# Embedding-bag sums by counting: gathered rows added side by side, three groups to a burst, an earlier start of counting

## What was changed

The gathered portions are taken table by table. A portion is added elementwise to an accumulator of five rows a sample (`g_acc`), the first two portions of a table with each other, and once a table the five are reduced, straight to the place where the result is wanted. The buffer of a table's first portion is therefore released with that of its second. The memset of all raw buffers' last 32 partitions goes from DVE to POOL, cut to the columns that no load fills in some partition, and the loads of the first four pieces don't wait for it; the memset of the gathered sums is dropped. Four groups are counted ahead of the first MLP and two behind each of its four products. A burst counts three groups and then accumulates rows in that proportion (22, 23, 22, 23, 8), so a slot has five bursts in place of seven.

```diff
     NCNT = 3
+    NB = -(-NG // NCNT)
+    BURST = [min(NCNT * b, NG) * ROWS // NG for b in range(NB + 1)]
...
     RAW, SMALL = 10, 9
+    TAIL = PIECE.index(LAST)
...
     GN = NSLOT * GJ
-    NSUM = G * BAG // GJ
+    NSTEP = BAG // GJ
+    NSUM = G * NSTEP
...
         g_buf = [g_rows[:, i * GN * E:(i + 1) * GN * E].rearrange("p (s j e) -> p s j e", s=NSLOT, j=GJ) for i in range(NGB)]
-        g_sum = sb("gathered_sum", [P, NSLOT, E], fp32)
+        g_acc = sb("gathered_added", [P, NSLOT, GJ, E], fp32)
...
 
+        def adds_until(n):
+            g, step = divmod(n, NSTEP)
+            return g * (NSTEP - 1) + max(step, 1)
...
 
             load_index(0)
+            sp.dma_start(g_row[:, :], gather_index[:, :]).then_inc(g_idx_loaded, 16)
             with nc.allow_non_contiguous_dma(reason="bias columns, once"):
...
-                sp.dma_start(g_row[:, :], gather_index[:, :]).then_inc(g_idx_loaded, 16)
...
                     sp.dma_start(dst, src).then_inc(dense_loaded, 16)
-            sp.wait_ge(tails_zero, 1)
             for c in range(NC):
+                if c == TAIL:
+                    sp.wait_ge(tails_zero, RAW)
                 load_piece(c)
             load_index(1)
...
-            sp.wait_ge(g_summed, NSUM)
+            sp.wait_ge(g_added, adds_until(NSUM - 1))
...
                                     base=0, pattern=[[-1, P]], channel_multiplier=1).then_inc(constants, 1)
+            pool.wait_ge(constants, 3)
+            for n in range(RAW):
+                c = n % NC
+                w = 0 if c >= TAIL else (PIECE[c + 1] - PIECE[c]) * E
+                nc.gpsimd.memset(raw[n][P - 32:P, w:], 0.0).then_inc(tails_zero, 1)
+                pool.wait_ge(tails_zero, n + 1)
             pool.wait_ge(rows_ready, G)
             for n in range(NSUM):
-                step, g = divmod(n, G)
+                g, step = divmod(n, NSTEP)
                 if n >= NGB:
-                    pool.wait_ge(g_summed, n - NGB + 1)
+                    pool.wait_ge(g_added, adds_until(n - NGB))
                 for x in range(GN):
                     s, j = divmod(x, GJ)
                     c = (g * NSLOT + s) * BAG + step * GJ + j
@@ -310,15 +327,26 @@
                 dve.wait_ge(rest_ready, n + 1)
                 nc.vector.tensor_tensor(last, left, second, ALU.subtract).then_inc(table_split, 1)
 
-            def sum_gathered(n):
-                m, i = divmod(n, 2)
+            def add_gathered(n):
+                g, step = divmod(n, NSTEP)
+                if step == 0:
+                    return
                 dve.wait_ge(gathered[n % NGB], (n // NGB + 1) * (16 * GN))
-                dve.wait_ge(g_added, n + 1)
-                nc.vector.tensor_reduce(g_sum[:, :, :], g_buf[n % NGB][:, :, :, :].rearrange("p s j e -> p s e j"),
-                                        AX.X, ALU.add).then_inc(g_summed, 1)
-                dve.wait_ge(g_summed, n + 1)
-                pooled = g_pool[:, m % (G // 2), :].rearrange("p (s i e) -> p s i e", s=NSLOT, i=2)[:, :, i, :]
-                nc.vector.tensor_tensor(pooled, pooled, g_sum[:, :, :], ALU.add).then_inc(g_added, 1)
+                if step == 1:
+                    dve.wait_ge(gathered[(n - 1) % NGB], ((n - 1) // NGB + 1) * (16 * GN))
+                    if g >= 1:
+                        dve.wait_ge(g_summed, g)
+                    before = g_buf[(n - 1) % NGB]
+                else:
+                    dve.wait_ge(g_added, adds_until(n) - 1)
+                    before = g_acc
+                nc.vector.tensor_tensor(g_acc[:, :, :, :], before[:, :, :, :], g_buf[n % NGB][:, :, :, :], ALU.add
+                                        ).then_inc(g_added, 1)
+                if step == NSTEP - 1:
+                    dve.wait_ge(g_added, adds_until(n))
+                    pooled = g_pool[:, g // 2, :].rearrange("p (s i e) -> p s i e", s=NSLOT, i=2)[:, :, g % 2, :]
+                    nc.vector.tensor_reduce(pooled, g_acc[:, :, :, :].rearrange("p s j e -> p s e j"), AX.X, ALU.add
+                                            ).then_inc(g_summed, 1)
...
                         if (k, p) in SUM_AT and 1 <= t <= NSUM // 2:
-                            sum_gathered(2 * (t - 1) + SUM_AT.index((k, p)))
+                            add_gathered(2 * (t - 1) + SUM_AT.index((k, p)))
...
 
-            nc.vector.memset(raw_all[P - 32:P, :], 0.0).then_inc(tails_zero, 1)
-            nc.vector.memset(g_pool[:, :, :], 0.0).then_inc(g_added, 1)
...
 
+            for n in range(4):
+                copy_counts(0, n)
             act.wait_ge(dense_loaded, 6 * 16)
             for m in range(KH):
-                if m == KH - 1:
-                    for n in range(2):
-                        copy_counts(0, n)
                 relu(h_d[:, m, :], ps_acc[m % 2][:, :], b_d1[:, m:m + 1], m + 1)
-            for n in range(2, 3 + KH):
+                for n in range(4 + 2 * m, 6 + 2 * m):
+                    copy_counts(0, n)
+            for n in range(4 + 2 * KH, NG):
                 copy_counts(0, n)
             relu(dense_x[:, :], ps_acc[KH % 2][0:E, :], b_d2[:, :], KH + 1)
-            for n in range(3 + KH, NG):
-                copy_counts(0, n)
...
 
-            def accumulate(t, k, c):
+            def accumulate(t, k, b):
                 cnt = counts[k % 2][:, :].rearrange("p (l b) -> p l b", b=SLOT)
-                part = parts_of(t * NC + c)
-                if k == 0:
-                    pe.wait_ge(table_split, t * NC + c + 1)
-                if c == 0:
+                if b == 0:
                     if k == 0 and t >= 2:
                         pe.wait_ge(joined, t - 1)
                     pe.wait_ge(counts_ready, t * GT + (k + 1) * NG)
-                for l in range(PIECE[c], PIECE[c + 1]):
+                for l in range(BURST[b], BURST[b + 1]):
+                    c = sum(l >= x for x in PIECE[1:])
+                    part = parts_of(t * NC + c)
+                    if k == 0 and l in (PIECE[c], BURST[b]):
+                        pe.wait_ge(table_split, t * NC + c + 1)
                     for x in range(3):
                         n = 3 * l + x
                         h = n % 2 * HALF
@@ -451,15 +477,15 @@
                         last = nc.tensor.matmul(ps_acc[t % 2][h:h + HALF, k * SLOT:(k + 1) * SLOT],
                                                 part[x][:, w:w + E], cnt[:, l, :],
                                                 start=(n < 2), stop=(n >= 3 * ROWS - 2))
-                if c == NC - 1:
-                    last.then_inc(slot_done, 1)
-                elif k == NSLOT - 1:
-                    last.then_inc(piece_used, 1)
+                    if l == ROWS - 1:
+                        last.then_inc(slot_done, 1)
+                    elif k == NSLOT - 1 and l == PIECE[c + 1] - 1:
+                        last.then_inc(piece_used, 1)
...
                     pe.wait_ge(constants, 3)
-                    pe.wait_ge(g_added, NSUM + 1)
+                    pe.wait_ge(g_summed, G)
...
 
+            for n in range(4):
+                count_group(0, n)
             pe.wait_ge(layer1_loaded, 2 * 16)
             for m in range(KH):
-                if m == KH - 1:
-                    for n in range(2):
-                        count_group(0, n)
                 if m >= 2:
                     pe.wait_ge(mlp_used, m - 1)
                 product(ps_acc[m % 2][:, :], [(w_d1[:, k, m * P:(m + 1) * P], xT[:, k, :]) for k in range(KD)])
-            for n in range(2, 4):
-                count_group(0, n)
+                for n in range(4 + 2 * m, 6 + 2 * m):
+                    count_group(0, n)
             pe.wait_ge(dense_loaded, 6 * 16)
             pe.wait_ge(mlp_used, KH)
-            for k in range(KH):
-                product(ps_acc[KH % 2][0:E, :], [(w_d2[:, k, :], h_d[:, k, :])], start=(k == 0), stop=(k == KH - 1))
-                count_group(0, 4 + k)
-            for n in range(4 + KH, NG):
+            product(ps_acc[KH % 2][0:E, :], [(w_d2[:, k, :], h_d[:, k, :]) for k in range(KH)])
+            for n in range(4 + 2 * KH, NG):
                 count_group(0, n)
             pe.wait_ge(mlp_used, KH + 1)
             for t in range(T):
                 for k in range(NSLOT):
-                    for c in range(NC):
-                        for g in range(2 * c, min(2 * c + 2, NG)):
+                    for b in range(NB):
+                        for g in range(NCNT * b, min(NCNT * b + NCNT, NG)):
                             n = (k + 1) * NG + g
                             if n < GT:
                                 count_group(t, n)
                             elif t < T - 1:
                                 count_group(t + 1, n - GT)
-                        accumulate(t, k, c)
+                        accumulate(t, k, b)
```

More of the change, by code:

```diff
@@ L163, in embedding_bag_mlp_program @@
         gathered = [sem(f"gathered{i}") for i in range(NGB)]
-        g_summed = sem("gathered_rows_summed")
-        g_added = sem("gather_added")
```

(2 more changed lines are left out.)

## The program it belongs to

```python
def _mlp(x, w1, b1, w2, b2):
    h = jax.nn.relu(x @ w1.T + b1)
    return jax.nn.relu(h @ w2.T + b2)
dense_x = _mlp(dense_features, d_w1, d_b1, d_w2, d_b2)        # (512, 512) -> (512, 64)
pooled = jax.vmap(lambda tbl, idx: jnp.take(tbl, idx, axis=0).sum(axis=1))(emb_tables, sparse_features)
emb_x = jnp.transpose(pooled, (1, 0, 2)).reshape(512, -1)     # 26 tables x 64
features = jnp.concatenate([dense_x, emb_x], axis=1)
logits = _mlp(features, o_w1, o_b1, o_w2, o_b2)               # (512, 1)
```

## Where the time went without the edit

| | |
|---|---|
| time, median of 3 runs | 1349.93 us (1348.29 to 1351.59) |
| the profiled execution's time | 1351.51 us |
| its span in the profile | 1349.6 us |
| mean granted clock of PE | 0.982 of full speed |
| PE busy | 1239.1 us (92%) |
| DVE busy | 1239.8 us (92%) |
| ACT busy | 1066.3 us (79%) |
| POOL busy | 918.0 us (68%) |
| gathered sums, first and last start | 119.6 and 1218.7 us |
| chain that ended last | DVE 46%, PE 43%, issue 9% |

### Profiler output for the unedited kernel

The page is one execution under the profiler, slowest core; times in us unless marked ns, Lnnn a source line. Parts: engine busy times, 40 slices in busy tenths (PEclk is TensorE's granted clock), DMA queues, the critical chain, the costliest instruction groups (busy, mean ns, idle before and its releaser), DMA issues.

```text
span 1349.6 us, 80068 instructions
## 1 busy us (share of the span) xinstructions
PE 1239.1 (92%) x37304; PEld 1068.9 (79%) x37304; DVE 1239.8 (92%) x1716; ACT 1066.3 (79%) x1177; POOL 918.0 (68%) x807
## 2 busy tenths in 40 slices
PE   6899898999999999899898998999989999898998
PEld 2788787888888789788787888888878888787943
DVE  6999998999999999999999999999999999999500
ACT  3789787888888879798897888988879888887801
POOL 4873778777777777777777777777777877730000
PEclk9899999999999999899999999999999999999999
DMA  6232424324243232433324243232432424325020
GB/s 198 64 85 56 107 66 108 89 75 99 53 133 80 72 85 75 105 76 106 85 67 111 69 107 85 75 99 66 120 85 68 93 69 123 86 62 159 6 77 1
DMA packets 60104, 116.11 MB, mean 86 GB/s; under 512 B 19073, under 2 KB 21889, under 8 KB 59776
## 3 DMA queue, kind: packets, MB, share of 16 engines
q1 hardware_dynamic: 34176, 84.73, 21.6%
q0 software_dynamic: 25600, 26.27, 10.6%
HBM read 108.30 MB, written 2.62 MB: 82 GB/s over the span
## 4 chain that ended last, share of the span: by engine, by line
DVE 46%; PE 43%; issue 9%; ACT 1%; DMA 1%; SPq 0%; DVEq 0%
DVE onehots L294 29%; PE ps_pooled L451 27%; PE ps_counts L432 11%; DVE table_rest L309 7%; DVE gathered_sum L317 5%; PE ps_counts L469 4%; DVE table_last_part L311 2%; PE ps_pooled L469 2%; ACT counts L379 1%; DVE lo_twice L279 1%; DVE pooled_stage L329 1%; DMA counts<-d_w1T 1%; DVE gathered_pooled L321 0%; DVE hi_twice L276 0%; DVE quotient L273 0%
## 5 line engine op out<-in xcount | busy, mean ns | idle before, releaser
L379 ACT ACTIVATE counts<-ps_counts 128x980 bf16<-128x980 f32 (+1 forms) x1144 | 1045.5, 984 | 196.1 <-PE ps_counts L432 178.3
L263 POOL DMA_INDIRECT gathered_rows<-tables,gather_row x800 | 917.1, 1146 | 276.1 <-issue 242.9
L451 PE MATMUL ps_pooled<-counts,table_rest 128*64 128x128 bf16 x8624 | 854.2, 223 | 12.6 <-issue 12.4
L451 PE MATMUL ps_pooled<-counts,table_raw 128*64 128x128 bf16 x8624 | 833.3, 223 | 18.7 <-issue 16.1
L451 PE MATMUL ps_pooled<-counts,table_last_part 128*64 128x128 bf16 x8624 | 818.3, 221 | 8.1 <-issue 7.8
L451 PEld LDWEIGHTS ps_pooled<-counts,table_raw 128*64 128x64 bf16 x8624 | 724.0, 111 | 70.1 <-issue 16.9
L451 PEld LDWEIGHTS ps_pooled<-counts,table_rest 128*64 128x64 bf16 x8624 | 744.9, 111 | 14.8 <-issue 14.6
L451 PEld LDWEIGHTS ps_pooled<-counts,table_last_part 128*64 128x64 bf16 x8624 | 740.7, 112 | 13.1 <-issue 12.8
L294 DVE TENSOR_TENSOR onehots<-hi_twice,ramp 128x1280 bf16<-128x1280 bf16 (+1 forms) x616 | 468.7, 761 | 22.7 <-PE ps_counts L432 22.4
L432 PE MATMUL ps_counts<-onehots 50*128 50x98 bf16 x11264 | 374.4, 206 | 55.8 <-DVE onehots L294 27.1
L294 DVE TENSOR_TENSOR onehots<-lo_twice,ramp 128x980 bf16<-128x980 bf16 (+1 forms) x616 | 380.5, 618 | 0.0
(11 more groups left out here) (31 smaller groups left out, 111.9 us busy)
## 6 DMA issues: line engine op xcount, KB each, us to landing
table_raw<-tables SPq DMA_DIRECT2D x88, 448.0 KB
table_raw<-tables SPq DMA_DIRECT2D x44, 416.0 KB
gathered_rows<-tables,gather_row POOLq DMA_INDIRECT x800
table_raw<-tables SPq DMA_DIRECT2D x22, 336.0 KB
index<-bag_index SPq DMA_DIRECT2D x22, 128.0 KB
table_raw<-tables SPq DMA_DIRECT2D x44, 60.0 KB
pooled_spill<-pooled_stage SPq DMA_DIRECT2D x10, 256.0 KB
counts<-pooled_spill SPq DMA_DIRECT2D x1, 2560.0 KB, 10.6
```

The lines of the kernel that those rows point to most:

```text
L263: nc.gpsimd.indirect_dma_start(g_buf[n % NGB][:, s, j, :], None, tables.rearrange("t v e -> (t v) e"), bass.IndirectOffsetOnAxis(g_row[:, ...
L379: nc.scalar.activation(out, src, ACT.Copy).then_inc(counts_ready, 1)
L451: last = nc.tensor.matmul(ps_acc[t % 2][h:h + HALF, k * SLOT:(k + 1) * SLOT], part[x][:, w:w + E], cnt[:, l, :], start=(n < 2), stop=(n >= ...
```

## Timing with the edit

Change in run time: +1.3%.

The kernel became slower: 1368.53 us (median of 4, 1365.76 to 1371.99) against 1350.48 us, a ratio of 1.0134 (95% interval 1.0105 to 1.0163). The profiled execution has a span of 1369.8 us, 20.2 us more than before. DVE's busy time fell as meant, from 1239.8 to 1188.5 us; POOL's rose from 918.0 to 950.3 us.

What follows compares the result with a forecast made beforehand. DVE set the pace in the middle, but POOL's gathers would take over, leaving some 17 us of DVE's 52; shorter bursts in the last table add 2 to 4. So 1350 - 17 - 3 = 1330 us, range 1312 to 1343 us.

Steps and rivals of the forecast that it cites:

- the bursts: Last table, where neither POOL nor DVE is the pace: shorter bursts gain 2 to 4 us.
- the end of POOL's gathers: End of the table phase: 37 portions x 28.9 us end at about 1195 us, 1200 with some hindrance by two-input adds.
- DVE's relief: Table phase: 40 x 2.9 = 116 us of DVE work becomes 64, about 2.6 us less per table, 52 in all.
- POOL takes over the pace: Table phase: POOL's gathers, 57.7 us a table, set the pace; last add by 1202 instead of 1218.7; some 17 us remain.
- the forecast allowed 5: POOL's gathers: some hindrance by the longer two-input adds moves their end from about 1195 to 1200 us.
- POOL's first buffers: Start of the table phase: they come free only with the second sum's place, estimated at 124 us after an earlier start.
- matter little: Table phase: five bursts mean four fewer PE switches per slot, of little worth while PE isn't the pace.
- The rival of the prediction: Adds hold POOL up 1 us each and three-group bursts make PE wait for ScalarE's copies: 1356 us; chance of slower 0.04.

## Looking back

### Why the prediction was wrong

The forecast was 1330 us, the measured time 1368.5 us. The main cause of the slower kernel: the change put two new limits under the table phase, each of which alone makes the kernel slower than before (1350 us). All four kernels here have the earlier start, which alone takes 5 us off:

| us | seven bursts of two groups | five bursts of three groups |
|---|---|---|
| sums reduced as before (the old sums) | 1344.7 | 1368.8 |
| gathered rows added side by side | 1362.1 | 1368.5 (the change) |

Bursts of three cost 24.2 us, the adds 17.4 us, and both together 23.9: they don't add up; each limit hides a part of the other. Two steps of the prediction failed: the bursts, which it put at a gain of 2 to 4 us, and the end of POOL's gathers, which it put 31 us too early. Either alone leads out of its range.

- **DVE's relief, "about 2.6 us less per table or 52 us": the mechanism was right, the worth was not.** An add took 1.485 us as estimated, and DVE's busy time fell by 51.3 us, the memset at the start included. But DVE's time was the pace only as long as POOL and PE were quicker. With half the gathers left out and the seven bursts put back, so that neither limit acts, the kernel took 1312.4 us, 32 us less than with the old sums and seven bursts. There PE had become the pace, with 71% of the chain.
- **"POOL takes over the pace": right, but mis-sized.** The last add was forecast by 1202 us and came at 1232.9. Two terms were short. A two-input fp32 add holds a gather up for most of its own length (2.28 us beside an add, 1.01 us next to it, 0.95 us under the old reduce). Counted in the trace, the gathers that adds overlapped took 40.4 us longer in all than 1.01 us each, about 1.2 us for each of the 34 adds that met one; those beside the old reduces and their small adds took 11.7 us longer. So the 800 gathers took 27.7 us more; the forecast allowed 5. And POOL's first buffers came free at 131 us, not at 124 (122 in the kernel before). Together that is about the 36 us by which the last gather moved. Putting just the first add one place earlier took 8 us off the time (1360.4 us), which shows that POOL's end counted.
- **Bursts of three "matter little" while PE isn't the pace, and bring 2 to 4 us at the end: here the mechanism failed, and not only the size.** The step counted saved switches between counting and accumulating, and never asked what a longer burst does to the engines around it. Bursts of three cost 24.2 us with the old sums, where DVE and not PE had most of the chain of work that ended last (59% with seven bursts), and 24.9 us with half the gathers left out (1337.3 against 1312.4 us). Nor did they gain at the end: from the start of the last sum to the end of the span it took 134.4 us with bursts of three and 134.5 us with seven, both with the old sums. Up to 841 us of the changed kernel no gathered row was waited for, and the tables still took 56.8 us each, hardly less than the 57.3 us before (once a table DVE joins the two halves of its sums; the first and the fourteenth of these joins start at 103.64 and 841.60 us now, and started at 105.93 and 850.26 us).
- **The rival of the prediction named the right pair and the wrong wait.** It had adds that hinder POOL, and bursts that make PE wait for ScalarE's copies. That wait grew only from 3.2 to 5.5 us. What grew is PE's idle time for which the profile names no releaser: 60.1 us before, 89.6 us after. In two pairs that differ by the bursts alone it rises with them (45.5 to 84.4 us with the old sums, and 47.8 to 84.3 us with half the gathers left out), and DVE's wait for PE's counts to release one-hot buffers rises with it (21.3 to 39.9, and 38.6 to 62.3 us).

What in the longer bursts makes these waits is not settled. Two candidates are left.

The first is PE's supply of instructions. The DMA records of the traces have 296 packets of 16 KB on the instruction queue, some 4.2 us apart. Between 100 and 1200 us, all 41 idle stretches of PE of over 0.6 us without a named releaser ended 1.2 to 1.8 us after the landing of such a packet, with half the gathers left out and bursts of three, and so did all 25 with seven; in the kernel before it was 35 of 35. Of the stretches of that length put to other releasers 5 of 9 did in that pair, and 2 of 17 in the kernel before. So PE most likely waits for instructions there, and 1.6 times as often with bursts of three. The Trainium skill, "Runtime: NRT & Kernel Launch", section "Instruction fetch mechanics", says that instructions are refilled in 16 KiB blocks and that the cost of crossing from one to the next is mostly hidden. The packets agree with the size, and most of them with the second: with half the gathers left out and bursts of three, such a stretch followed 41 of 262 landings. Why longer bursts meet more of them no run here shows.

The second stands in the kernel: the one-hots are made in chunks of two groups, so with bursts of three two of a slot's seven chunks (the second and the fifth) are used up only in the next burst, and their buffers come free later. DVE's waits for the buffers of these two rose from 5.5 to 19.3 us with half the gathers left out, and from 4.5 to 12.2 us with the old sums, by the traces. That is a part of the rise in its waits. No run tried longer bursts that end with a chunk.

The granted clock explains little of it. Over all runs its mean was lower with bursts of three (0.985 against 0.990 with half the gathers left out, 0.975 against 0.986 with the old sums), so a part of the 24 us may come with it. But in the two profiled executions with half the gathers left out, 23 us apart in time, PE's clock was at the lower of its two levels for the same 30.6 us between 100 and 1240 us. With the old sums, the executions at clocks of 0.977 to 0.981 are still 17 to 22 us apart.

### What to carry to other kernels

A chain of waits names the limit that came last, not the one behind it: here POOL had 64% of the chain, and putting the old sums back, which shortened POOL's gathers again, gained nothing (1368.8 against 1368.5 us), since a second limit stood at the same time. When a change has several parts, undo each alone and both together before giving one of them the blame. An engine that isn't the pace can still delay the one that is: bursts of three on PE cost 24.2 us where DVE led. When an engine is relieved, look first at the engines whose work per table comes close behind, and at what the replacement instruction does to an engine that runs beside it. And a fixed place in an in-order queue is a schedule for another engine as well: one add 13 us earlier moved the end of 740 gathers.

### What was unexpected of the hardware

A two-input fp32 add on DVE of 1.48 us stretched an indirect DMA's issue on POOL from 1.01 to 2.28 us, while a one-input fp32 reduce of 2.44 us left it at 0.94 to 0.95 us; beside nothing but the two-input table splits a gather of the kernel before took 1.23 us on average. The Trainium skill, "SBUF — State Buffer", section "Who interferes with whom", says that a DVE instruction with two SBUF inputs contends with a GpSimd instruction that reads SBUF, and that a reduce never does: the trace agrees. The same section tells of a probe in which a tensor_tensor didn't stall a DMA, and infers that descriptor generation needs only the write interface, which a tensor_tensor leaves free. For these gathers, which read their row numbers from SBUF, the measurement decides otherwise: their issue was held up by about 1.2 us for each add that met one.
